# Cross attention and 64 gated experts: the routing weights expanded once per eleven blocks, short copies and normalisations on ScalarE, another order in the attention units

**Trace summary.** How to read it: one execution, slowest core, us unless ns; L and a number is a source line. 1 busy time by engine, 2 the same in 40 slices (tenths; PEclk the granted TensorE clock), 3 DMA queues, 4 the chain that set the end, 5 groups by cost and what they waited for, 6 DMA issues and landing times.

```text
span 1205.7 us, 28981 instructions
## 1 busy us (share of the span) xinstructions
PE 1123.0 (93%) x8464; PEld 560.4 (46%) x8464; DVE 788.0 (65%) x1520; ACT 591.0 (49%) x1013; POOL 561.6 (47%) x545
## 2 busy tenths in 40 slices
PE   6988888888887899999999999999999999999998
PEld 3555555555564334444444444444444444444443
DVE  3467778677676786666666666666666666666665
ACT  3444544444433545555555555555555555555554
POOL 5144244243310455555555555555555555555554
PEclk8998999898897999999999999999999999999999
DMA  4011221121100000000000000000000000000000
GB/s 162 20 53 40 55 57 41 54 57 26 33 2 1 1 0 0 1 0 0 9 0 0 0 9 0 0 9 0 0 9 0 0 0 9 0 0 9 0 0 17
DMA packets 25705, 20.30 MB, mean 17 GB/s; under 512 B 2000, under 2 KB 25424, under 8 KB 25552
## 3 DMA queue, kind: packets, MB, share of 16 engines
q1 hardware_dynamic: 25680, 19.96, 5.7%
HBM read 17.86 MB, written 2.10 MB: 17 GB/s over the span
## 4 chain that ended last, share of the span: by engine, by line
PE 84%; DVE 9%; issue 4%; ACT 2%; POOL 1%; DVEq 0%; ACTq 0%; POOLq 0%
PE ps L1168 20%; PE ps L1170 19%; PE ps L1169 19%; PE ps L1041 6%; PE ps L1183 6%; PE ps L993 2%; PE ps L1020 2%; PE ps L1027 1%; PE ps L990 1%; DVE score L739 1%; PE ps L958 1%; DVE sum_r L708 1%; PE ps L1005 1%; PE ps L946 1%; PE ps L960 1%
## 5 line engine op out<-in xcount | busy, mean ns | idle before, releaser
L422 POOL TENSOR_TENSOR k_st<-p_s,q_st 128x512 f16<-128x512 f32 x368 | 426.7, 1160 | 403.2 <-ACT q_st L599 386.2
L594 ACT ACTIVATE p_s<-ps 128x512 f32<-128x512 f32 x368 | 219.7, 597 | 381.1 <-PE ps L1170 380.7
L860 DVE TENSOR_TENSOR p_s<-p_s,ps 128x512 f32<-128x512 f32 x368 | 253.0, 688 | 220.7 <-PE ps L1170 150.0
L1168 PE MATMUL ps<-x2t_hi,w_hi 128*128 (+1 forms) x736 | 279.9, 380 | 1.8 <-ACT rwt L528 1.2
L869 DVE TENSOR_TENSOR p_s<-p_s,ps 128x512 f32<-128x512 f32 x352 | 242.2, 688 | 60.1 <-DVE p_s L860 39.7
L1169 PE MATMUL ps<-x2t_lo,w_hi 128*128 (+1 forms) x736 | 279.2, 379 | 0.0
L1170 PE MATMUL ps<-x2t_hi,w_lo 128*128 (+1 forms) x736 | 279.2, 379 | 0.0
L599 ACT ACTIVATE q_st<-p_s 128x512 f16<-128x512 f32 x368 | 228.9, 622 | 11.0 <-DVE p_s L869 9.1
L1168 PE MATMUL ps<-q_st,w_hi 128*128 128x512 f16 x368 | 139.6, 379 | 7.5 <-POOL k_st L422 6.7
L1170 PE MATMUL ps<-q_st,w_lo 128*128 128x512 f16 x368 | 139.5, 379 | 0.0
L1169 PE MATMUL ps<-k_st,w_hi 128*128 128x512 f16 x368 | 139.5, 379 | 0.0
(11 more groups left out here) (128 smaller groups left out, 1087.0 us busy)
## 6 DMA issues: line engine op xcount, KB each, us to landing
w_in<-w_all_dram SPq DMA_DIRECT2D x48, 184.0 KB, 2.4
x_in<-x_dram SPq DMA_DIRECT2D x8, 256.0 KB, 3.3
c_in<-ctx_dram SPq DMA_DIRECT2D x8, 256.0 KB, 3.7
m_in<-mask_dram SPq DMA_DIRECT2D x8, 256.0 KB, 2.8
out_dram<-xn SPq DMA_DIRECT2D x8, 256.0 KB, 2.3
onehot_s<-onehot_dram SPq DMA_DIRECT2D x1, 1408.0 KB, 10.2
sel_s<-sel_dram SPq DMA_DIRECT2D x1, 512.0 KB, 7.2
cst<-consts_dram SPq DMA_DIRECT2D x1, 98.0 KB, 3.3
```

The source lines that it names most:

```text
L422: g.tensor_tensor(h_lo[:, k % 2, :], h_f[:, k % 2, :], h_hi[:, k % 2, :], ALU.subtract).then_inc(s_hl, 1)
L594: a.activation(sg[:, k % 2, :], bank(k % 2), ACT.Silu).then_inc(s_sg, 1)
L860: v.tensor_tensor(gu[:, k % 2, :], sg[:, k % 2, :], bank(2 + k % 2), ALU.mult).then_inc(s_gup, 1)
L1168: t.matmul(out, w_hi[:, w_at], a, start=start, stop=False)
```

**Timings so far.**

| what | before |
|---|---|
| time, median of 3 (lowest to highest) | 1210.2 us (1206.4 to 1213.8) |
| the profiled execution: own time / span | 1207.5 us / 1205.7 us |
| PE, DVE, ACT, POOL busy over the span | 1123.0, 788.0, 591.0, 561.6 us |
| 140 to 190 us (attention): PE, DVE, ACT, POOL busy | 42.38, 38.37, 24.04, 20.49 us of 50 |
| 340 to 380 us (end of attention): PE busy, granted clock | 30.33 us of 40, 0.87 |
| 700 to 800 us (experts): PE, DVE, ACT, POOL busy | 99.89, 63.82, 51.71, 53.31 us of 100 |
| 700 to 800 us: matmuls on PE | 462 |
| granted clock, mean; 440 to 1200 us | 0.976; 1.00 |

**Computes.**

```python
def _layernorm(x, axis=-1, eps=1e-05):
    m = jnp.mean(x, axis=axis, keepdims=True)
    v = jnp.var(x, axis=axis, keepdims=True)
    return (x - m) / jnp.sqrt(v + eps)
...
        y = x @ W.T + b
        return y.reshape(B, -1, NUM_HEAD, D_K).transpose(0, 2, 1, 3)
...
    score = jnp.einsum('bhtd,bhsd->bhts', qh, kh) / math.sqrt(D_K)
    score = jnp.where(mask[:, None, :, :] == 0, jnp.float32(-60000.0), score)
    attn = jax.nn.softmax(score, axis=-1)
    out = jnp.einsum('bhts,bhsd->bhtd', attn, vh)
    out = out.transpose(0, 2, 1, 3).reshape(B, -1, DIM)
    return out @ Wo.T + bo
...
        logits = x @ gate_w.T
        scores = jax.nn.sigmoid(logits)
        scores_for_choice = scores + gate_bias[None, :]
        grp = scores_for_choice.reshape(T, NG, E // NG)
        group_scores = jnp.sum(jax.lax.top_k(grp, 2)[0], axis=-1)
        _, gidx = jax.lax.top_k(group_scores, TOPK_GROUP)
...
        masked = jnp.where(emask > 0, scores_for_choice, 0.0)
        _, topk_idx = jax.lax.top_k(masked, TOP_K)
        topk_w = jnp.take_along_axis(scores, topk_idx, axis=1)
        topk_w = topk_w / (jnp.sum(topk_w, axis=-1, keepdims=True) + 1e-20)
        topk_w = topk_w * ROUTED_SCALE
...
    def _mlp(x, gw, uw, dw):
        return jax.nn.silu(x @ gw.T) * (x @ uw.T) @ dw.T
...
    expert_out = jax.vmap(lambda gw_, uw_, dw_: _mlp(x, gw_, uw_, dw_))(Wg, Wu, Wd)
    routed = jnp.einsum('eth,te->th', expert_out, rw)
    shared = _mlp(x, Sg, Su, Sd)
...
x = x + _L0_xattn_ref(_layernorm(x, axis=-1), ctx_1024, ctx_1024, mask_BxSxS2_ik1, ...)
x = x + _L0_ffn_ref(_layernorm(x, axis=-1), ...)
```

**Modification.** In the experts, the rows of the weights are reordered on the host: four sets of SE = 16 experts, and in each of the SB = 11 blocks of a set every expert has SR = 8 of the 128 rows. All blocks of a set then need the same expanded routing weights, so `expand` runs four times per chunk and leaves them in bank 4 or 5 for eleven blocks. The loops over turns of four blocks are written out.

In attention, the context comes transposed from the host, and its transposes and copies are left out. VectorE's copies of the maxima and its normalisations go to ScalarE (an activation with scale and bias; GpSimd computes the bias). The maxima are transposed into the bank of the other unit's key scores instead of bank 7, after the scores of the next unit. The selections of k go through bank 6 instead of bank 0, the selections and projections are placed anew among the units, and the routing of chunk c - 1 ends in the units of chunk c + 1 (for the last two chunks in the first chunk of experts).

```diff
-
-
-CHAIN_FIRST, CHAIN_INNER = 4, 27
+SE = 16
...
         MAIN, TAIL = (bank(6), s_b6), (bank(7), s_b7)
-        TAIL_USES = ["wo", "x2t", "gate", "rwt"]
-        HEAD_BANK = {"ct": 2, "xt": 3, "k": 4, "q": 5, "v": 7, "selq0": 6, "selq1": 2}
+        TAIL_USES = ["wo", "x2t", "gate", "rwt_prev", "rwt"]
+        HEAD_BANK = {"xt": 3, "k": 4, "q": 5, "v": 7, "selk0": 2, "selq0": 6, "selq1": 3}
+
+        def max_bank(u):
+            return bank(2 + 2 * ((u + 1) % 2))
...
+                n = NU * c + u
+                p0 = 64 * (u % 2)
+                wait(act, s_mxt, n + 1)
+                wait(act, s_st, n - 1)
+                a.activation(max_rows[p0:p0 + 64, :], max_bank(u)[p0:p0 + 64, 0:T], ACT.Copy).then_inc(s_rows, 1)
 
             def copy_q(c, place=MAIN):
...
-            def stack_k(c, b):
+            def stack_k(c, b, place=MAIN):
                 n = CB * c + b
                 wait(act, s_ks, n + 1)
                 wait(act, s_sts, 2 * n - 2)
-                a.activation(k_st[:, b % 2, :, :].rearrange("p j t -> p (j t)"), bank(0), ACT.Copy).then_inc(s_kst, 1)
+                a.activation(k_st[:, b % 2, :, :].rearrange("p j t -> p (j t)"), place[0], ACT.Copy).then_inc(place[1], 1)
 
             def stack_q(c, b, place=MAIN):
...
                 for u in range(NU):
-                    b = u // 2
+                    copy_rows(c, u)
+                    if u == 0:
+                        stack_k(c, 1)
+                    if u == 1:
+                        stack_q(c, 2)
+                    if u == 2:
+                        stack_k(c, 2)
+                    if u == 3 and prev:
+                        copy_x2t(c - 1)
+                    if u == 4:
+                        stack_k(c, 3)
+                    if u == 5 and nxt:
+                        copy_q(c + 1)
+                    if u == 6 and nxt:
+                        stack_q(c + 1, 0)
+                    if u == 7 and nxt:
+                        stack_q(c + 1, 1)
+
+                    exp(c, u)
+                    if u == 0 and prev:
+                        copy_v(c)
+                    if u == 1 and nxt:
+                        norm_x(c + 1)
                     if u == 2 and nxt:
                         copy_xnt(c + 1)
-                    if u == 3 and prev:
-                        copy_x2t(c - 1)
-
-                    exp(c, u)
-                    if u == 2 and nxt:
-                        copy_cnt(c + 1)
+                    if u == 2 and prev:
+                        norm_x2(c - 1)
                     if u == 3 and prev:
                         exp_gate(c - 1)
+                        high_x2t(c - 1, after(c, "x2t"))
+                    if u == 4:
+                        stack_q(c, 3)
                     if u == 5 and nxt:
-                        stack_q(c + 1, 0)
-                    if u == 7 and nxt:
-                        copy_v(c + 1)
-                    if u in (0, 2, 4):
-                        stack_k(c, b + 1)
-                    elif u == 6 and nxt:
-                        stack_k(c + 1, 0)
-                    if u == 3 and nxt:
-                        copy_q(c + 1)
                         high_q(c + 1, after(c, "q"))
-                    if u == 5 and nxt:
                         copy_k(c + 1)
                         high_k(c + 1, after(c, "k"))
-                    if u in (0, 2):
-                        stack_q(c, b + 2)
-                    elif u == 6 and nxt:
-                        stack_q(c + 1, 1)
-                    if u == 4 and prev:
-                        high_x2t(c - 1, after(c, "x2t"))
+                    if u == 6 and nxt:
+                        stack_k(c + 1, 0)
                     if prev and nxt:
-                        for piece in {0: (0,), 1: (1, 2), 2: (3,), 3: (4,), 5: (5, 6), 7: (7,)}.get(u, ()):
+                        for piece in {0: (0,), 1: (1,), 2: (2,), 3: (3,), 4: (4,), 5: (5,), 6: (6,), 7: (7,)}.get(u, ()):
                             high_weights(c, piece)
-                    if u == 7 and prev:
-                        copy_rwt(c - 1)
+                    if u == 7 and prev and not (isinstance(c, int) and c == 1):
+                        copy_rwt(c - 2)
 
             chunk(0, False, True)
-            with act.Fori(1, NC - 1) as c:
+            chunk(1, True, True)
+            with act.Fori(2, NC - 1) as c:
...
                                 negate=True).then_inc(s_max, 1)
 
...
-                p0 = 64 * (u % 2)
-                wait(dve, s_mxt, n + 1)
-                wait(dve, s_st, n - 1)
-                v.tensor_copy(max_rows[p0:p0 + 64, :], bank(7)[p0:p0 + 64, 0:T]).then_inc(s_rows, 1)
-
             def invert_sums(c, b):
                 wait(dve, s_pv, CB * c + b + 1)
                 wait(dve, s_on, CB * c + b)
...
                     if u == 1 and prev:
                         x2_moments(c - 1, after(c, "wo"))
-                    if u == 2 and prev:
...
-                        expert_scores(c - 1, after(c, "gate"))
...
-                        group_scores()
-                    if u == 5 and prev:
-                        compare_groups()
-                        keep_groups()
-                    if u == 6 and prev:
-                        find_best()
+                    if u == 2 and twice:
                         pick_experts()
                         sum_weights()
+                    if u == 3 and twice:
+                        weigh_experts(c - 2)
+                    if u == 4 and prev:
+                        expert_scores(c - 1, after(c, "gate"))
+                    if u == 5 and prev:
+                        group_scores()
+                    if u == 6 and prev:
+                        compare_groups()
                     if u == 7 and prev:
...
@@ -865,8 +878,10 @@
                 if routed is None:
                     v.tensor_copy(h_f[:, k % 2, :], gu[:, k % 2, :]).then_inc(s_h, 1)
                 else:
-                    dve.wait_ge(s_rwe, routed + 1)
-                    v.tensor_tensor(h_f[:, k % 2, :], gu[:, k % 2, :], bank(4 + k % 2), ALU.mult).then_inc(s_h, 1)
+                    c, r = routed
+                    if r % SB == 0:
+                        wait(dve, s_rwe, NS * c + r // SB + 1)
+                    v.tensor_tensor(h_f[:, k % 2, :], gu[:, k % 2, :], bank(4 + r // SB % 2), ALU.mult).then_inc(s_h, 1)
 
...
-            def ctx_transpose(c, done, place=MAIN):
-                wait(pe, s_c, 16 * (c + 1))
-                transpose4(lambda b: c_in[:, b, :], done, s_ct, place)
 
             def project(w, src, done, signal, place=MAIN):
                 wait(pe, place[1], done)
@@ -961,10 +971,10 @@
                                    start=False, stop=True)
                 ins.then_inc(signal, 1)
 
-            def select_k(c, b, maxima):
+            def select_k(c, b, done, place=MAIN):
                 wait(pe, s_kl, c + 1)
-                wait(pe, s_max, maxima)
-                select(bank(0), b, (k_hi, k_lo), k_sel, s_ks)
+                wait(pe, place[1], done)
...
@@ -1006,11 +1015,10 @@
                 ins.then_inc(s_sts, 1)
 
             def max_transpose(c, u):
-                p0 = 64 * (u % 2)
-                wait(pe, s_max, NU * c + u + 1)
-                if u % 2:
-                    wait(pe, s_on, CB * c + (u - 1) // 2)
-                t.matmul(bank(7)[p0:p0 + 64, 0:T], negmax[:, p0:p0 + 64], ident_b[:, :],
+                n, p0 = NU * c + u, 64 * (u % 2)
+                wait(pe, s_max, n + 1)
+                wait(pe, s_exp, n)
+                t.matmul(max_bank(u)[p0:p0 + 64, 0:T], negmax[:, p0:p0 + 64], ident_b[:, :],
                          start=True, stop=True).then_inc(s_mxt, 1)
 
             def mask_and_max(c, u):
@@ -1028,10 +1036,10 @@
...
@@ -1088,8 +1096,8 @@
             def first_slot(c):
 
                 key_scores(c, 0)
+                scores(c, 1, 0)
                 max_transpose(c, 0)
-                scores(c, 1, 0)
 
             first_slot(0)
 
@@ -1103,58 +1111,64 @@
                     b = u // 2
                     if u:
                         key_scores(c, u)
+
+                    ready = {2: "selk1", 4: "selk2", 6: "selq3"}
+                    if 0 < u < NU - 1:
+                        scores(c, u + 1, after(c, ready[u + 1]) if u + 1 in ready else 0)
+                    elif u and nxt:
+                        scores(c + 1, 0, after(c, "selk0"))
+                    if u:
                         max_transpose(c, u)
 
-                    ready = {2: start(c), 4: after(c, "selq2"), 6: after(c, "selq3")}
-                    if 0 < u < NU - 1:
-                        scores(c, u + 1, ready.get(u + 1, 0))
-                    elif u and nxt:
-                        scores(c + 1, 0, after(c, "selq0"))
-
                     if u in (2, 4, 6):
-                        attend(c, u // 2 - 1, NU * c + u + 1)
+                        attend(c, u // 2 - 1)
                     elif u == 0 and prev:
```

(193 more changed lines are left out.)

138 lines of the change are left out of this document (66 added, 72 removed), and 11 rows, old and new, of the table USES.

**Estimate beforehand.** TensorE was taken as the limit in the experts, with the chain behind a block nearly as long; in attention TensorE's waits counted. Gains of 45 + 25 + 10 = 80 us gave 1130 us, range 1108 to 1160.

**Effect.** The kernel now needs 5.9% less time.

| | before | after |
|---|---|---|
| time, median of 4 (lowest to highest) | 1212.0 us (1206.4 to 1215.7) | 1140.2 us (1137.7 to 1141.8) |
| ratio after / before, 95% interval | | 0.941 (0.937 to 0.945) |
| span of the profiled execution | 1205.7 us | 1138.2 us |
| first gate matmul of the experts | 385.5 us | 361.2 us |
| from there to the transposes that end the first two chunks' products | 209.7 us | 202.5 us |

The change takes 72 us off, 67.5 us between the two profiled spans. The first gate matmul of the experts splits these: 24.3 us come from attention, 43.2 us from the experts, of which 7.2 in the first two chunks' stretch and 36.1 in the six that follow. The last row adds up the granted clock of 200 windows of 2 us, each counted as 2 x (1 - clock) / 0.5 us; the windows that follow are at 1.00, but for the last microseconds.

A forecast was written before the change was run, and what follows sets the result against it.

The forecast's parts named there:

- The experts, 45 us forecast: Experts: 320 fewer matmuls free at most 70 us; the chain leaves 0.13 of 0.22 us per block, 45 us over 352 blocks.
- the sum that was forecast: Experts: chain of 3.40 us to down plus 0.65 us for three matmuls, at least 4.05 us for two blocks.
- The written-out loops, feared to stall: Part of the opposite case: the written-out loops stall on their instructions, helping bring the kernel to 1225 us.
- The maxima in attention, 25 us forecast: Attention: TensorE's waits for copies of the maxima on loaded VectorE, about 35 us over the stage, of which 25 go.
- the sentence that ScalarE's new work fits into its idle half: Attention: ScalarE's new work, some 0.3 to 0.5 us a piece, fits into that engine's idle half.
- its way to the other side: ScalarE's in-order queue delays maxima and bank 6 1 us in 64 units, loops stall, experts gain nothing: 1225 us; slower by over 1%: 0.02.
- the context's transposes (5): Attention: leaving out the context's transposes, four per chunk, is worth about 5 us.
- the shorter end of attention (5): End of the last chunk's attention: the routing that leaves it is worth about 5 us.

**Why the prediction was right in the experts and missed two costs in attention.**

The forecast was 1130 us with a range of 1108 to 1160; the kernel took 1140.2 us. The main cause of the outcome is the expansion of the routing weights once per eleven blocks: with this part alone the kernel took 1160.0 to 1169.1 us against 1208.4, by the ratio of 0.964 some 44 of the 72 us. That the total lies so near the forecast is in part luck: in attention a gain larger than forecast met two costs that were not forecast.

**The experts, 45 us forecast, 43 measured.** The step was that 320 matmuls of 0.22 us, 70 us, leave TensorE, but that the chain from gate through SiLU, high half and low half to down allows no period, the time from one block to the next, below 2.03 us, where nine matmuls need 1.94. The period after is 2.02 us, with 4.05 us for two blocks, the sum that was forecast, though two of its terms missed and cancelled: from the high half to the low half it took 0.83 us where 0.76 was set down, and from the end of GpSimd's instruction to down 0.06 where 0.14 was. The written-out loops, feared to stall, did not: from 380 us on no wait of TensorE is for the issue of its instructions. That it is the chain was shown by shortening GpSimd's instruction from 1.16 to 0.67 us with every matmul kept: the kernel took 1104.2 us, and the period was 1.94. The distance of the matmuls' starts, 0.216 us for 512 columns, agrees with the Trainium skill, "TensorE: Matmul & The Clock Gate", section "Wait — 56ns, not 53.3ns?", which gives 215.7 ns at the full clock.

**The maxima in attention, 25 us forecast.** The step was that the waits for VectorE's copies of the maxima go (28.4 us in 300, 35 over the stage) and 10 us of them come back. Those waits went entirely. The step that failed is the sentence that ScalarE's new work fits into its idle half: idle time on average said nothing of what would stand ahead of the new work in ScalarE's queue. One copy of the maxima per chunk stands behind the split of the weights, which waits for a load that SyncE issues late, since SyncE now waits first for the projection of v, to load the next context; that put 2.8 us of waiting on TensorE per chunk. The forecast had named such a delay as its way to the other side, as 1 us in each of 64 units; it came in one unit of eight. With the context's load alone moved behind the weight loads the kernel took 1127.1 us, and that wait was gone. And the second normalisation, 1.64 us on ScalarE, stands behind the exponential and another copy; TensorE waits 1.5 us per chunk for it. With that back on VectorE too the kernel took 1098.1 us. So about 40 us (42 between the medians, 39 by the ratios) of what the change could give were lost in two places of a queue, all but 3 of them in attention.

**The clock, not in the forecast.** TensorE ran at half its clock for 64.9 us of the first 400, and before the change for 54.6. Matmuls of 512 columns start 0.43 us apart at half clock and 0.216 at full clock, so where TensorE sets the pace half of such time is lost: by this estimate 5 us more after the change than before it, and up to 32 us in all. With both waits removed the time at half clock was 0, so up to 32 of the 44 us between the two profiled spans (1138.2 and 1094.5) are the clock. A sum of waits alone therefore undervalued each of them, those that left as well as those that came. The Trainium skill, on the same page in "What's actually happening", says that the gate knows two states only, 1.2 and 2.4 GHz; the windows of 2 us here show 0.5 and 1.0 and mixtures at the borders.

**Attention as a whole, 35 us forecast, 24.3 measured.** These are a gain that was larger than forecast and two costs that were not forecast: with the costs removed the experts began at 320.2 us, 65 us earlier than before the change. By the estimate above the clock is up to 27 of those 65 us, half of 54.6; how the rest divides among the maxima (25 us forecast), the context's transposes (5), the shorter end of attention (5) and the new order was not measured.

**The end of attention.** The routing of the last two chunks now ends in the first chunk of experts. The first stretch of experts, from their first gate matmul to the end of two chunks, took 202.5 us after the change and 199.7 us where only the experts' part was changed. With the second normalisation off ScalarE it took 199.8 us with the routing of both chunks in it, so the added routing costs under 1 us there, and the normalisation in ScalarE's queue 3 us, with the half clock that follows its wait.

**What to carry to other kernels.**

When one engine is relieved, add up the chain behind a block as carefully as the engine's own work: here it allowed 43 of 70 us, and the next step is the instruction of 1.16 us on GpSimd, not another matmul. Before moving work to an engine that is half idle, look at what stands ahead of it in that engine's queue and what that waits for, through to the queue that issues the loads: a load that waits for its buffer holds back every load behind it. Where a wait of TensorE can be seen, look at the clock of the microseconds behind it as well.

**What the runs showed that I had not expected.**

The granted clock fell after waits of only 1.5 and 2.8 us on TensorE (0.57 over 8 and 4 us), but not after each: in the kernel before there were four waits of 2.69 us, ending at 118.9, 163.4, 208.1 and 255.6 us, after which the windows of 2 us stay at 1.00. So what makes the clock fall is not shown here, beyond that it never fell in attention once both waits were gone, though five waits of 1.5 us for GpSimd's spread of v were left there. Executions of one kernel differ by it: with the context's load moved behind the weight loads, four executions took 1120.1 us at a mean clock of 0.984, 1126.8 and 1127.3 at 0.976, and 1130.1 at 0.973, and the kernel with the normalisation moved too, whose clock stays at 0.997 to 0.999, spreads over 3 us only.

Normalising four tiles of 128x128 takes 1.64 us on ScalarE and 1.11 us on VectorE, in the runs with it on either.
